# A decoder kernel on eight Trainium2 cores: self-attention values by full-width matmuls; in the narrow cross-attention offsets on GpSimd, a bias row in bf16 parts, values by head parity

## The chip, the cores and the metric

One Trainium2 chip, eight cores, each running the same program on its own order of the sequences. The metric is the device time of the slowest core in microseconds (us). Engines are named as in the profile: PE is TensorE (PEld its weight loads), DVE is VectorE, ACT is ScalarE, POOL is GpSimd, SP is SyncE, which issues the loads.

## The reference, cut to what matters

The kernel computes two decoder layers over x of 128 sequences x 64 tokens x 128 features. The change touches the first two blocks of layer 0, which every core computes for all 64 tiles of 128 tokens (two sequences):

```python
x = x + _L0_attn_ref(_layernorm(x), Wq, Wkv, Wout, bout, rel_emb)
#   16 heads of 64; one key and one value head shared by all; sim + bias, causal softmax
#   out = einsum('bhij,bjd->bhid', attn, v); out @ Wout + bout
x = x + _L0_xattn_ref(_layernorm(x), ctx, mask, Wq, bq, Wk, bk, Wv, bv, Wo, bo)
#   16 heads of 8; scores = q.k * scale + mask; softmax; out @ Wo.T + bo
```

After them come an 8-bit feed-forward, two narrow self-attentions, a wide cross-attention and a last linear part, which stay as they are.

## The kernel before, in words

Each block is a function with a program of its own for every engine. Within a function the order of work is written as a list of (lag, piece) pairs given to `skewed`: step u of the loop runs each piece on tile u - lag, in the order of the list, so several tiles are in flight and the order on an engine is fixed. Waits are semaphore counts: `after(eng, sem, t, back)` waits until the step of tile t - back is done.

**Wide self-attention** (`wide_self_attention`). Per tile DVE and POOL make the layer norm's scale and offset, ACT applies them (L704), PE transposes the tile into the PSUM bank `misc` (L596), ACT copies the high f16 half to `xT` (L698, `turned`) and DVE subtracts it from PSUM for the low half (L773, `xT_low`). Products are made of three f16 terms (`PARTS`). PE's order in a step is: scores of tile u-4 (L640), transposition u-2 (L596), first half of the queries u-3 (L622), probabilities times values u-8 (L663), keys and values u-3 (L604, L608), second half of the queries (L622), transposed probabilities u-7 (L649), output product u-8 (L676, L679). The keys wait for `xlo_done` of the next tile as well, since the transposition shares their bank. The values need both sequences of the tile on both halves of the partitions, so L608 makes each 64 x 64 block twice, once for each half (u), in 12 matmuls with 64 stationary and 64 moving columns.

The softmax goes over four engines: DVE adds the bias (L780, twice), takes the maximum (L787); POOL subtracts it (L874); ACT takes the exponential (L726); DVE sums (L792), inverts (L798); POOL multiplies (L880). DVE's order in a step: statistics (L762, L768), residual (L811), sums of u-6, `xT_low` of u-2, inverse of u-6, bias of u-4, low half of the output (L803) of u-8, maximum of u-4. ACT's order: apply u-1, exponential u-5, `turned` u-2, queries, output parts u-8 (L739, L740), keys and values (L711), queries, probabilities u-7 (L733).

**Narrow cross-attention** (`narrow_cross_attention`). PE's order in a step: `attend` u-8 (32 small records for the numerators, L1319, 16 for the denominators, L1323), `output` u-9 (L1346, and L1347, which adds the bias row as a product over one partition), `scores` u-3 (L1302), `turn` u-1 (transposition, L1277), `project` u-2 (queries L1288, keys L1289, values L1290), `turn_probs` u-6 (L1334). `turn` of tile u-1 waits for `o_done` of tile u-8, which DVE gives in the same step: `normalise` (reciprocal of the denominators L1444, product L1447) reads the bank that `turn` writes.

DVE's order in a step: statistics of u (L1414, L1417) and of the feed-forward's norm, u-10 (L1458), `offset` u-1 (L1424), `offset_ffn` u-11 (L1472), `normalise` u-8, aggregate (L1465), residual u-9 (L1452), in one step of four a maximum over four tiles (L1480), mask and maximum of the scores u-3 (L1433, L1438). POOL: `shift` u-4 (L1506), `rsqrt` u (L1517, L1522), `blocks` u-2 (L1529, the keys spread over blocks). ACT: apply u-1 (L1397), `apply_ffn` (L1404), exponential u-5 (L1382), `turned` (L1358), keys and queries u-2 (L1365, L1367), `values` u-2 (L1375, four copies of 64 partitions x 64), probabilities u-6 (L1390).

Of the kernel before, what the change touches and what calls it, by code (L numbers as in the profile page):

```python
# [16 lines left out]
BF16 = mybir.dt.bfloat16  # L17
# [5 lines left out]
P = 128  # L23
D = 128
# [508 lines left out]
def wide_self_attention(k):  # L533
# [8 lines left out]
    with ExitStack() as ctx:  # L542
        sb, ps, sem = allocator(nc, ctx, "sa")
        norm = new_norm(nc, ctx, "sa")
        xT = sb("xT", [P, 2, 2, P], F16)
# [16 lines left out]
        xhi_done, xlo_done = sem("xT_high"), sem("xT_low")  # L562
# [17 lines left out]
        with nc.Block() as block:  # L580
# [8 lines left out]
            def _(pe):  # L589
# [9 lines left out]
                def key_value(t, ring):  # L599
                    s = t % 2  # L600
                    pe.wait_ge(xlo_done, min(t + 2, NT))
                    after(pe, x_done, t, 6)
                    for n, (a, b) in enumerate(PARTS):
                        pe.matmul(k_psum, k["a_wkk2"][:, a, :], xT[:, s, b, :], start=n == 0, stop=n == 2)  # L604
                    for i in range(2):
                        for n, (a, b) in enumerate(PARTS):
                            for u in range(2):
                                last = pe.matmul(v_psum[u * S:(u + 1) * S, i * DH:(i + 1) * DH], xT[:, s, b, i * S:(i + 1) * S],  # L608
                                                 k["a_wv2"][:, a, :], start=n == 0, stop=n == 2)
                    last.then_inc(kv_psum, 1)  # L610


                def queries(half):
                    def piece(t, ring):
                        s = t % 2
                        after(pe, xlo_done, t)
                        if 2 * t + half > 0:
                            pe.wait_ge(q_done, 2 * t + half)
                        for c in range(4):
                            ch = 4 * half + c  # L620
                            for n, (a, b) in enumerate(PARTS):
                                last = pe.matmul(qq[:, c * P:(c + 1) * P], k["a_wq2"][:, a, ch * P:(ch + 1) * P], xT[:, s, b, :],  # L622
                                                 start=n == 0, stop=n == 2)
                        last.then_inc(q_psum, 1)
                    return piece
# [66 lines left out]
            def _(act):  # L692

                def turned(t, ring):
                    after(act, norm["xT_psum"], t)
                    after(act, q_psum, t, 2, per=2)
                    after(act, kv_psum, t, 2)
                    act.activation(xT[:, t % 2, 0, :], xT_psum, ACT.Copy).then_inc(xhi_done, 1)  # L698
# [58 lines left out]
            def _(dve):  # L757
# [13 lines left out]
                def xT_low(t, ring):  # L771
                    after(dve, xhi_done, t)
                    dve.tensor_tensor(xT[:, t % 2, 1, :], xT_psum, xT[:, t % 2, 0, :], ALU.subtract).then_inc(xlo_done, 1)  # L773
# [436 lines left out]
def narrow_cross_attention(k):  # L1210
# [7 lines left out]
    with ExitStack() as ctx:  # L1218
        sb, ps, sem = allocator(nc, ctx, "ca")
        stats, ff_stats, xn = sb("stats", [P, 2, 6]), sb("ff_stats", [P, 2, 6]), sb("xn", [P, 2, D])  # L1220
        mv, ve, rstd, ff_off = sb("mv", [P, 2, 2, 2]), sb("ve", [P, 2, 2]), sb("rstd", [P, 2, 2]), sb("ff_off", [P, 2])
# [16 lines left out]
        off = sb("off", [P, 2])  # L1238
# [13 lines left out]
        y_psum, x_done, off_done = sem("y_psum"), sem("x"), sem("offset")  # L1252

        with nc.Block() as block:
# [15 lines left out]
            def _(pe):  # L1270
# [9 lines left out]
                def project(t, ring):  # L1280
# [5 lines left out]
                    after(pe, v_done, t, 1, per=4)  # L1286
# [3 lines left out]
                    pe.matmul(m2[:, 2 * P:3 * P], contextT[:, s, :], k["c_wv"][:, :], start=True, stop=True).then_inc(qkv_psum, 1)  # L1290
# [15 lines left out]
                def attend(t, ring):  # L1306
# [3 lines left out]
                    after(pe, v_done, t, per=4)  # L1310
# [28 lines left out]
                def output(t, ring):  # L1339
# [5 lines left out]
                    pe.wait_ge(v_done, 4 * min(t + 7, NT))  # L1345
                    pe.matmul(m2[:, 3 * P:4 * P], oT[:, s, :], k["c_wo"][:, :], start=True, stop=False)  # L1346
                    pe.matmul(m2[:, 3 * P:4 * P], k["ones"][0:1, :], k["c_row"][0:1, :], start=False, stop=True).then_inc(y_psum, 1)  # L1347
# [4 lines left out]
            def _(act):  # L1352
# [40 lines left out]
                def apply(t, ring):  # L1393
# [3 lines left out]
                    act.activation(xn[:, s, :], tile_of(X, t), ACT.Identity, bias=off[:, s:s + 1],  # L1397
# [12 lines left out]
            def _(dve):  # L1410

                def measure(t, ring):
# [3 lines left out]
                    after(dve, rstd_done, t, 2)  # L1416
# [51 lines left out]
                def offset_ffn(t, ring):
                    s = ring % 2
                    after(dve, rstd_done, t + FF_LAG)  # L1470
                    after(dve, ff_normed, t, 2)
                    dve.tensor_scalar(ff_off[:, s:s + 1], mv[:, s, 1, 0:1], rstd[:, s, 1:2], -1.0,  # L1472
                                      ALU.mult, ALU.mult).then_inc(ff_off_done, 1)
# [24 lines left out]
                skewed(dve, NT, [(0, measure), (10, measure_ffn), (1, offset), (11, offset_ffn), (8, normalise), (10, aggregate_ffn), (9, residual), (12, largest_ffn), (3, softmax), (0, zero), (2, head_columns)], 8)  # L1498

            @block.gpsimd  # L1500
            def _(pool):
# [7 lines left out]
                def rsqrt(step):  # L1509
# [12 lines left out]
                    pool.tensor_tensor(rstd[:, s, kinds], ve[:, s, kinds], k["neg_half"][:, 0:width], ALU.pow).then_inc(rstd_done, 1)  # L1522

# [761 lines left out]
```

## Time and profile before

| | |
|---|---|
| median of 3 runs | 1090.65 us (1089.0 to 1091.93) |
| the profiled execution | 1089.45 us |
| its span on the slowest core | 1087.7 us |
| spans of the eight cores | 1082.9 to 1087.7 us |
| granted TensorE clock, mean of each core | 0.956 to 0.961 |
| busy share over the span: PE, DVE, ACT, POOL | 88%, 78%, 74%, 67% |

Busy shares are means over all the stages. The wide self-attention takes some 18 to 479 us of the span, a short preparation follows, and the narrow cross-attention runs from 486 to about 815 us. A matmul's busy time is its latency; many are in flight together, so what one costs is read from the starts of those that follow each other. The 1.75 us between span and time lie outside the instructions.

### The profile page before, as it was taken

The numbers are of one execution on the slowest core, as the hardware profiler recorded it, in microseconds if no ns is written. First come the engines' busy times: TensorE is split into PE (matmuls) and PEld (weight loads), VectorE is DVE, ScalarE is ACT, GpSimd is POOL, SyncE is SP. The second block draws the span as 40 slices with busy tenths as digits, with TensorE's granted clock in tenths as the row PEclk, the third lists the DMA queues.
The fourth block names the chain that finished last, engine by engine and source line by source line (L and its number), as shares of the span: only waits on it lengthen the run. The fifth ranks groups of instructions, "written<-read, shape, count | busy, mean of one in ns | idle before, by whom it ended". The sixth has DMA issues, their size and how long they took to land. (4 is left out here: it accounts for less than half of the span.)

```text
span 1087.7 us, 44361 instructions; the slowest of 8 cores (1082.9 to 1087.7 us)
## 1 busy us (share of the span) xinstructions
PE 956.5 (88%) x17617; PEld 750.9 (69%) x17617; DVE 847.9 (78%) x1978; ACT 802.9 (74%) x1910; POOL 726.7 (67%) x808
## 2 busy tenths in 40 slices
PE   4799999999999999976999999999987664997795
PEld 3688888888888888754766667666662222786684
DVE  2677777777777787746999999999983998764794
ACT  2577888877777777636898998989966973885673
POOL 2677888877777777628877777777755512993342
PEclk9999999999999999996999999999997996899898
DMA  6600000000000000000001000010000000000000
GB/s 150 174 15 4 3 4 2 4 3 4 3 3 3 3 3 3 3 8 21 25 22 25 21 25 23 24 24 21 24 3 1 1 1 0 2 2 2 2 4 21
DMA packets 38831, 18.68 MB, mean 17 GB/s; under 512 B 16291, under 2 KB 38118, under 8 KB 38630
## 3 DMA queue, kind: packets, MB, share of 16 engines
q1 hardware_dynamic: 38196, 15.79, 5.9%
q8 instruction: 144, 2.36, 0.9%
q14 instruction: 57, 0.47, 0.2%
q10 hardware_dynamic: 434, 0.07, 0.0%
HBM read 15.32 MB, written 0.52 MB: 15 GB/s over the span
## 5 line engine op out<-in xcount | busy, mean ns | idle before, releaser
L874 POOL TENSOR_TENSOR sa_sc<-sa_sc,sa_mx 128x1024 f32<-128x1024 f32 x64 | 122.8, 1919 | 58.6 <-DVE sa_mx L787 58.6
L880 POOL TENSOR_TENSOR sa_sc<-sa_sc,sa_rs 128x1024 f32<-128x1024 f32 x64 | 121.7, 1902 | 39.3 <-DVE sa_rs L798 38.5
L1506 POOL TENSOR_TENSOR ca_sc<-ca_sc,ca_mx 128x1024 f32<-128x1024 f32 x64 | 121.7, 1901 | 6.8 <-DVE ca_mx L1438 6.7
L726 ACT ACTIVATE sa_sc<-sa_sc 128x1024 f32<-128x1024 f32 x64 | 67.7, 1057 | 72.7 <-POOL sa_sc L874 72.7
L622 PE MATMUL sa_qq<-sa_xT,w_a_wq 128*128 128x128 f16 x1536 | 109.9, 222 | 0.0
L622 PEld LDWEIGHTS sa_qq<-sa_xT,w_a_wq 128*128 128x128 f16 x1536 | 96.4, 101 | 3.6
L1529 POOL TENSOR_TENSOR ca_kz<-ca_kT,w_constant 128x512 f32<-128x512 f32 x64 | 66.7, 1043 | 43.5 <-ACT ca_kT L1365 43.3
L1433 DVE TENSOR_TENSOR ca_sc<-ca_ss,ca_mask 128x1024 f32<-128x1024 f32 x64 | 78.0, 1218 | 7.9 <-PE ca_ss L1302 7.4
L719 ACT ACTIVATE sa_qT<-sa_qq 128x512 f32<-128x512 f32 x128 | 76.5, 597 | 7.1 <-PE sa_qq L622 4.3
L1438 DVE TENSOR_REDUCE ca_mx<-ca_sc 128x16 f32<-128x1024 f32 x64 | 78.1, 1220 | 2.2
L780 DVE SCALAR_TENSOR_TENSOR sa_sc<-sa_ss,w_a_bias 128x512 f32<-128x512 f32 x128 | 78.4, 654 | 0.1
L640 PE MATMUL sa_ss<-sa_kv,sa_qT 64*64 64x64 f32 x4096 | 75.1, 222 | 3.1 <-ACT sa_qT L719 3.1
L787 DVE TENSOR_REDUCE sa_mx<-sa_sc 128x16 f32<-128x1024 f32 x64 | 77.4, 1210 | 0.1
L792 DVE TENSOR_REDUCE sa_sm<-sa_sc 128x16 f32<-128x1024 f32 x64 | 77.3, 1207 | 0.0
L640 PEld LDWEIGHTS sa_ss<-sa_kv,sa_qT 64*64 64x64 f32 x4096 | 66.4, 136 | 10.1 <-issue 4.0
L676 PE MATMUL sa_misc<-w_h,sa_oT 128*128 128x128 f32 x512 | 68.1, 276 | 4.5 <-DVE sa_oT L803 4.5
L1390 ACT ACTIVATE ca_pt<-ca_pp 128x512 f32<-128x512 f32 x128 | 69.4, 594 | 2.8 <-PE ca_pp L1334 1.2
L663 PE MATMUL sa_oo<-sa_pt,sa_kv 64*64 64x256 f32 x1024 | 70.0, 389 | 0.0
L733 ACT ACTIVATE sa_pt<-sa_pp 128x512 f32<-128x512 f32 x128 | 69.6, 596 | 0.3 <-PE sa_pp L649 0.3
L649 PE MATMUL sa_pp<-w_constant,sa_sc 128*128 128x128 f32 x512 | 67.6, 276 | 0.0
L1334 PE MATMUL ca_pp<-w_constant,ca_sc 128*128 128x128 f32 x512 | 67.1, 274 | 0.0
L1382 ACT ACTIVATE ca_sc<-ca_sc 128x1024 f32<-128x1024 f32 x64 | 67.0, 1047 | 0.0
(317 smaller groups left out, 2703.6 us busy)
## 6 DMA issues: line engine op xcount, KB each, us to landing
ca_contextT<-in_ctx_dram SPq DMA_DIRECT2D x64, 64.0 KB, 2.0
w_x<-in_x_dram SPq DMA_DIRECT2D x7, 512.0 KB, 8.5
ca_mask<-in_mask_BxSxS_ff_dram SPq DMA_DIRECT2D x64, 32.0 KB, 1.8
w_h<-in_L_attn_Wq_dram SPq DMA_DIRECT2D x1, 512.0 KB
w_h<-in_L_attn_Wout_dram SPq DMA_DIRECT2D x1, 512.0 KB
raw_x_wq<-in_L_xattn_Wq_dram SPq DMA_DIRECT2D x1, 512.0 KB
raw_x_wk<-in_L_xattn_Wk_dram SPq DMA_DIRECT2D x1, 512.0 KB
raw_x_wv<-in_L_xattn_Wv_dram SPq DMA_DIRECT2D x1, 512.0 KB
```

Of the source, the lines that this page charges most:

```text
L622: last = pe.matmul(qq[:, c * P:(c + 1) * P], k["a_wq2"][:, a, ch * P:(ch + 1) * P], xT[:, s, b, :], start=n == 0, stop=n == 2)
L640: last = pe.matmul(ss[e][i, ch * S:(ch + 1) * S], qT[r, s, ch, i], kv[r, ring, b, :], start=True, stop=True)
L663: last = pe.matmul(oo[u][e * DH:(e + 1) * DH, :].rearrange("p (m b i) -> p m b i", m=4, b=2)[:, :, b, :], kv[r, ring, 2 + b, :], pt[r, t % ...
L719: act.activation(qT[:, t % 2, 4 * half:4 * half + 4, :].rearrange("p c i -> p (c i)"), qq[:, :], ACT.Copy, scale=1.0 / W_SCALE).then_inc(q ...
L780: dve.scalar_tensor_tensor(out=sc[:, t % 4, e, :, :], in0=ss[e][:, :].rearrange("p (c j) -> p c j", j=S), scalar=scale, in1=k["a_bias"][:, ...
L787: dve.tensor_reduce(mx[:, t % 2, :], sc[:, t % 4, :, :, :].rearrange("p e c j -> p (e c) j"), AX.X, ALU.max).then_inc(max_done, 1)
L792: dve.tensor_reduce(sm[:, t % 2, :], sc[:, t % 4, :, :, :].rearrange("p e c j -> p (e c) j"), AX.X, ALU.add).then_inc(sum_done, 1)
L874: pool.tensor_tensor(v, v, bcast(mx[:, t % 2, :], 2, S), ALU.subtract).then_inc(shifted, 1)
L880: pool.tensor_tensor(v, v, bcast(rs[:, t % 2, :], 2, S), ALU.mult).then_inc(prob_done, 1)
L1433: dve.tensor_tensor(sc[:, ring % 4, :, :].rearrange("p (a h) j -> p a h j", a=4), ss[:, :, 0:256].rearrange("p a (h j) -> p a h j", j=S), ...
L1438: dve.tensor_reduce(mx[:, s, :], sc[:, ring % 4, :, :], AX.X, ALU.max).then_inc(max_done, 1)
L1506: pool.tensor_tensor(sc[:, ring % 4, :, :], sc[:, ring % 4, :, :], bcast(mx[:, s, :], 2, S), ALU.subtract).then_inc(shifted, 1)
```

## The change

In the wide self-attention the window `xT` gets 64 more columns, which repeat its first 64 (a DVE copy after `xT_low`, with a wait for it and a semaphore of its own). Six matmuls with 128 stationary columns, beginning at column 0 or 64, make the values of both halves at once; the second half of the partitions then holds the other sequence, which the index `2 + (b ^ u)` of the reader undoes.

In the narrow cross-attention both offsets go to POOL, behind `rsqrt`; the value product becomes four matmuls of 64 stationary and 64 moving columns, sorted by head parity, so that ACT copies in two pieces of 64 x 128 instead of four; and the bias row becomes three bf16 parts on 96 partitions, made once by seven DVE instructions, multiplied by ones over 32 in one bf16 matmul.

```diff
@@ wide_self_attention
-        xT = sb("xT", [P, 2, 2, P], F16)
+        xT = sb("xT", [P, 2, 2, P + S], F16)
...
+                    after(pe, turned_round, t)
                     for i in range(2):
                         for n, (a, b) in enumerate(PARTS):
-                            for u in range(2):
-                                last = pe.matmul(v_psum[u * S:(u + 1) * S, i * DH:(i + 1) * DH], xT[:, s, b, i * S:(i + 1) * S],
-                                                 k["a_wv2"][:, a, :], start=n == 0, stop=n == 2)
+                            last = pe.matmul(v_psum[:, i * DH:(i + 1) * DH], xT[:, s, b, i * S:i * S + P], k["a_wv2"][:, a, :],
+                                             start=n == 0, stop=n == 2)
...
-                                                 kv[r, ring, 2 + b, :], pt[r, t % 2, e, :, b * S:(b + 1) * S], start=True, stop=True)
+                                                 kv[r, ring, 2 + (b ^ u), :], pt[r, t % 2, e, :, b * S:(b + 1) * S], start=True, stop=True)
...
+                    after(dve, xlo_done, t)
+                    dve.tensor_copy(xT[:, t % 2, :, P:P + S], xT[:, t % 2, :, 0:S]).then_inc(turned_round, 1)
@@ narrow_cross_attention
-                    pe.matmul(m2[:, 2 * P:3 * P], contextT[:, s, :], k["c_wv"][:, :], start=True, stop=True).then_inc(qkv_psum, 1)
+                    for b in range(2):
+                        for r in range(2):
+                            at = 2 * P + b * 64
+                            last = pe.matmul(m2[r * 64:r * 64 + 64, at:at + 64].rearrange("p (n d) -> p n d", d=HD), contextT[:, s, b * 64:b * 64 + 64],
+                                             k["c_wv"][:, :].rearrange("p (n e d) -> p e n d", e=2, d=HD)[:, r, :, :], start=True, stop=True)
+                    last.then_inc(qkv_psum, 1)
...
-                    pe.matmul(m2[:, 3 * P:4 * P], k["ones"][0:1, :], k["c_row"][0:1, :], start=False, stop=True).then_inc(y_psum, 1)
+                    if t == 0:
+                        pe.wait_ge(row_split, 7)
+                    pe.matmul(m2[:, 3 * P:4 * P], row_ones[:, :], row_parts[:, :], start=False, stop=True).then_inc(y_psum, 1)
...
                     for r in range(2):
-                        for b in range(2):
-                            act.activation(vz[r * 64:r * 64 + 64, ring, b, :, :].rearrange("p c (q w) -> p (c q) w", q=2)[:, :, r * HD:r * HD + HD],
-                                           m2[b * 64:b * 64 + 64, 2 * P:3 * P].rearrange("p (n e d) -> p n e d", e=2, d=HD)[:, :, r, :],
-                                           ACT.Copy).then_inc(v_done, 1)
+                        rows = slice(r * 64, r * 64 + 64)
+                        act.activation(vz[rows, ring, :, :, :].rearrange("p b c (q w) -> p (b c q) w", q=2)[:, :, r * HD:r * HD + HD],
+                                       m2[rows, 2 * P:3 * P].rearrange("p (n d) -> p n d", d=HD), ACT.Copy).then_inc(v_done, 1)
...
-                def offset(t, ring):
-                    s = ring % 2
-                    after(dve, rstd_done, t)
-                    after(dve, xn_done, t, 2)
-                    dve.tensor_scalar(off[:, s:s + 1], mv[:, s, 0, 0:1], rstd[:, s, 0:1], -1.0,
-                                      ALU.mult, ALU.mult).then_inc(off_done, 1)
...
-                skewed(dve, NT, [(0, measure), (10, measure_ffn), (1, offset), (11, offset_ffn), (8, normalise), (10, aggregate_ffn), (9, residual), (12, largest_ffn), (3, softmax), (0, zero), (2, head_columns)], 8)
+                skewed(dve, NT, [(2, split_row), (0, measure), (10, measure_ffn), (8, normalise), (10, aggregate_ffn), (9, residual), (12, largest_ffn), (3, softmax), (0, zero), (2, head_columns)], 8)
...
+                    after(pool, rstd_done, step)
+                    if step < NT:
+                        pool.tensor_scalar(off[:, s, 0:1], mv[:, s, 0, 0:1], rstd[:, s, 0:1], -1.0, ALU.mult, ALU.mult).then_inc(off_done, 1)
+                    if step >= FF_LAG:
+                        pool.tensor_scalar(off[:, s, 1:2], mv[:, s, 1, 0:1], rstd[:, s, 1:2], -1.0, ALU.mult, ALU.mult).then_inc(ff_off_done, 1)
```

PE in the narrow cross-attention, one step in the middle of the stage. Before (a row's last figure is how many matmuls stand together; a shape is the output's):

```order
L1346 MATMUL ca_m<-w_c_wo,ca_oT 128x128
L1347 MATMUL ca_m<-w_c_row,w_ones 128x128
L1302 MATMUL ca_ss<-ca_kz,ca_qT 64x256 x8
L1277 MATMUL ca_m<-w_constant,ca_xn 128x128
L1288 MATMUL ca_m<-ca_xT,w_c_wq 128x128
L1289 MATMUL ca_m<-ca_contextT,w_c_wk 128x128
L1290 MATMUL ca_m<-w_c_wv,ca_contextT 128x128
L1334 MATMUL ca_pp<-w_constant,ca_sc 128x128 x8
```

Now:

```order
L1356 MATMUL ca_m<-w_c_wo,ca_oT 128x128
L1359 MATMUL ca_m<-ca_row_parts,ca_row_ones 128x128
L1312 MATMUL ca_ss<-ca_kz,ca_qT 64x256 x8
L1282 MATMUL ca_m<-w_constant,ca_xn 128x128
L1293 MATMUL ca_m<-ca_xT,w_c_wq 128x128
L1294 MATMUL ca_m<-ca_contextT,w_c_wk 128x128
L1298 MATMUL ca_m<-w_c_wv,ca_contextT 64x64 x4
L1344 MATMUL ca_pp<-w_constant,ca_sc 128x128 x8
```

The order is the same; the values are four narrow matmuls between two wide ones, and the bias row is another matmul at the same place.

DVE in the wide self-attention, one step. Before:

```order
L792 TENSOR_REDUCE sa_sm<-sa_sc 128x16
L773 TENSOR_TENSOR sa_xT<-sa_misc,sa_xT 128x128
L798 RECIPROCAL sa_rs<-sa_sm 128x16
L780 SCALAR_TENSOR_TENSOR sa_sc<-sa_ss,w_a_bias 128x512 x2
L803 SCALAR_TENSOR_TENSOR sa_oT<-sa_oo,sa_oT 128x512
L787 TENSOR_REDUCE sa_mx<-sa_sc 128x16
```

Now:

```order
L794 TENSOR_REDUCE sa_sm<-sa_sc 128x16
L773 TENSOR_TENSOR sa_xT<-sa_misc,sa_xT 128x128
L775 COPY sa_xT<-sa_xT 128x2x64
L800 RECIPROCAL sa_rs<-sa_sm 128x16
L782 SCALAR_TENSOR_TENSOR sa_sc<-sa_ss,w_a_bias 128x512 x2
L805 SCALAR_TENSOR_TENSOR sa_oT<-sa_oo,sa_oT 128x512
L789 TENSOR_REDUCE sa_mx<-sa_sc 128x16
```

The copy stands between the low half and everything that DVE does for the scores.

## Rows read from the trace of the kernel before

**Rows 1.** Busy time of each engine by stretch, core 1: us busy (xinstructions), granted clock, DMA
```profile
50.00:450.00 400.00, 399.75 (x8673) 344.06 (x8676) 308.41 (x610) 304.57 (x615) 311.07 (x360) 1.00 0.02 5
520.00:780.00 260.00, 244.26 (x4442) 179.85 (x4431) 253.61 (x600) 233.76 (x641) 205.22 (x219) 1.00 0.09 23
```
**Rows 2.** Timeline of PE, self-attention: start, busy us, engine, line, operation, shapes, [idle before]
```profile
251.62 0.34 PE L604 MATMUL sa_misc<-sa_xT,w_a_wkk 128*128 128x128 f16 x3
251.89 0.38 PE L608 MATMUL sa_misc<-w_a_wv,sa_xT 128*64 128x64 f16 x12
252.20 0.84 PE L622 MATMUL sa_qq<-sa_xT,w_a_wq 128*128 128x128 f16 x12
...
258.47 0.34 PE L604 MATMUL sa_misc<-sa_xT,w_a_wkk 128*128 128x128 f16 x3
```
**Rows 3.** Timeline of DVE, POOL and ACT, self-attention, the same cycle
```profile
250.69 0.29 DVE L773 TENSOR_TENSOR sa_xT<-sa_misc,sa_xT 128x128 f16<-128x128 f32 x1 [0.59 <-ACT sa_xT L698]
251.60 0.68 DVE L780 SCALAR_TENSOR_TENSOR sa_sc<-sa_ss,w_a_bias 128x512 f32<-128x512 f32 x1
252.44 0.69 DVE L803 SCALAR_TENSOR_TENSOR sa_oT<-sa_oo,sa_oT 128x512 f16<-128x512 f32 x1 [0.17 <-ACT sa_oT L739]
254.34 1.90 POOL L874 TENSOR_TENSOR sa_sc<-sa_sc,sa_mx 128x1024 f32<-128x1024 f32 x1 [0.81 <-DVE sa_mx L787]
256.28 1.06 ACT L726 ACTIVATE sa_sc<-sa_sc 128x1024 f32<-128x1024 f32 x1 [1.23 <-POOL sa_sc L874]
257.24 0.26 ACT L698 ACTIVATE sa_xT<-sa_misc 128x128 f16<-128x128 f32 x1
```
**Rows 4.** Timeline of DVE in the preparation: two short copies
```profile
479.41 0.16 DVE L475 COPY w_f_sg<-prep_fscale 128x3 f32<-128x3 f32 x1
479.48 0.16 DVE L476 COPY w_f_su<-prep_fscale 128x3 f32<-128x3 f32 x1
```
**Rows 5.** Instructions of L1444 in the cross-attention: ns min/median/max, first and last start
```profile
L1444 DVE RECIPROCAL ca_rden<-ca_m x59: 943/947/959, 515.8 to 795.8; 128x128 f32<-128x128 f32 x59
```
**Rows 6.** Timeline of DVE, cross-attention
```profile
626.43 0.20 DVE L1424 TENSOR_SCALAR ca_off<-ca_mv,ca_rstd 128x1 f32<-128x1 f32 x1
...
626.66 0.95 DVE L1444 RECIPROCAL ca_rden<-ca_m 128x128 f32<-128x128 f32 x1
627.64 0.29 DVE L1447 TENSOR_TENSOR ca_oT<-ca_m,ca_rden 128x128 f32<-128x128 f32 x1
...
628.11 0.68 DVE L1480 TENSOR_REDUCE w_largest_x<-w_h 128x1 f32<-128x512 f32 x1
628.70 1.22 DVE L1433 TENSOR_TENSOR ca_sc<-ca_ss,ca_mask 128x1024 f32<-128x1024 f32 x1
```
**Rows 7.** Timeline of PE, cross-attention
```profile
624.45 1.04 PE L1334 MATMUL ca_pp<-w_constant,ca_sc 128*128 128x128 f32 x8
...
625.89 0.62 PE L1323 MATMUL ca_m<-ca_pt,ca_vo 128*32 128x128 f32 x16
...
626.86 0.48 PE L1347 MATMUL ca_m<-w_c_row,w_ones 1*128 1x128 f32 x2
627.27 0.69 PE L1302 MATMUL ca_ss<-ca_kz,ca_qT 32*64 32x256 f32 x16
628.08 0.30 PE L1277 MATMUL ca_m<-w_constant,ca_xn 128*128 128x128 f32 x1
...
628.94 0.39 PE L1290 MATMUL ca_m<-w_c_wv,ca_contextT 128*128 128x128 f32 x2
629.16 1.04 PE L1334 MATMUL ca_pp<-w_constant,ca_sc 128*128 128x128 f32 x8
```
**Rows 8.** Timeline near the end of the stage, where DVE waits for PE
```profile
790.55 0.62 PE L1323 MATMUL ca_m<-ca_pt,ca_vo 128*32 128x128 f32 x16
...
791.24 0.96 DVE L1444 RECIPROCAL ca_rden<-ca_m 128x128 f32<-128x128 f32 x1 [0.25 <-PE ca_m L1323]
```
**Rows 9.** Timeline of POOL, self-attention: an offset there
```profile
257.12 0.26 POOL L867 TENSOR_SCALAR sa_off<-san_mv,san_rstd 128x1 f32<-128x1 f32 x1
```

More of the change, by code:

```diff
@@ L561, in wide_self_attention @@
         oo = [ps("oo0"), ps("oo1")]
-        xhi_done, xlo_done = sem("xT_high"), sem("xT_low")
+        xhi_done, xlo_done, turned_round = sem("xT_high"), sem("xT_low"), sem("xT_turned_round")
         q_psum, q_done, kv_psum, kv_done, off_done = sem("q_psum"), sem("q"), sem("kv_psum"), sem("kv"), sem("offset")
@@ L621, in piece @@
                             for n, (a, b) in enumerate(PARTS):
-                                last = pe.matmul(qq[:, c * P:(c + 1) * P], k["a_wq2"][:, a, ch * P:(ch + 1) * P], xT[:, s, b, :],
+                                last = pe.matmul(qq[:, c * P:(c + 1) * P], k["a_wq2"][:, a, ch * P:(ch + 1) * P], xT[:, s, b, 0:P],
                                                  start=n == 0, stop=n == 2)
@@ L697, in turned @@
                     after(act, kv_psum, t, 2)
-                    act.activation(xT[:, t % 2, 0, :], xT_psum, ACT.Copy).then_inc(xhi_done, 1)
+                    act.activation(xT[:, t % 2, 0, 0:P], xT_psum, ACT.Copy).then_inc(xhi_done, 1)
                 def apply(t, ring):
@@ L772, in xT_low @@
                     after(dve, xhi_done, t)
-                    dve.tensor_tensor(xT[:, t % 2, 1, :], xT_psum, xT[:, t % 2, 0, :], ALU.subtract).then_inc(xlo_done, 1)
+                    dve.tensor_tensor(xT[:, t % 2, 1, 0:P], xT_psum, xT[:, t % 2, 0, 0:P], ALU.subtract).then_inc(xlo_done, 1)
+                    after(dve, xlo_done, t)
+                    dve.tensor_copy(xT[:, t % 2, :, P:P + S], xT[:, t % 2, :, 0:S]).then_inc(turned_round, 1)
                 def bias(t, ring):
@@ L1285, in project @@
                     after(pe, k_done, t, 1)
-                    after(pe, v_done, t, 1, per=4)
+                    after(pe, v_done, t, 1, per=2)
                     after(pe, x_done, t, 7)
@@ L1309, in attend @@
                         pe.wait_ge(one, 4)
-                    after(pe, v_done, t, per=4)
+                    after(pe, v_done, t, per=2)
                     after(pe, p_done, t, per=2)
@@ L1396, in apply @@
                     after(act, xT_psum, t, 2)
-                    act.activation(xn[:, s, :], tile_of(X, t), ACT.Identity, bias=off[:, s:s + 1],
+                    act.activation(xn[:, s, :], tile_of(X, t), ACT.Identity, bias=off[:, s, 0:1],
                                    scale=rstd[:, s, 0:1]).then_inc(xn_done, 1)
@@ L1403, in apply_ffn @@
                     after(act, ff_off_done, t)
-                    act.activation(tile_of(k["H"], t), tile_of(X, t), ACT.Identity, bias=ff_off[:, s:s + 1],
+                    act.activation(tile_of(k["H"], t), tile_of(X, t), ACT.Identity, bias=off[:, s, 1:2],
                                    scale=rstd[:, s, 1:2]).then_inc(ff_normed, 1)
@@ L1415, in measure @@
                     after(dve, stats_done, t)
[L1416 removed]
+                    after(dve, off_done, t, 2)
                     dve.bn_aggr(mv[:, s, 0, :], stats[:, s, :]).then_inc(mv_done, 1)
[L1420 to L1425 removed]
                 def softmax(t, ring):
@@ L1463, in aggregate_ffn @@
                     after(dve, ff_stats_done, t)
-                    after(dve, rstd_done, t + FF_LAG, 2)
+                    after(dve, ff_off_done, t, 2)
                     dve.bn_aggr(mv[:, s, 1, :], ff_stats[:, s, :]).then_inc(ff_mv_done, 1)
[L1468 to L1473, printed above, removed]
                 def largest_ffn(t, ring):
@@ L1496, in head_columns, with split_row @@
                                 dve.memset(vo[e * 64:e * 64 + 64, q, at:at + HD], 1.0).then_inc(one, 1)
-                skewed(dve, NT, [(0, measure), (10, measure_ffn), (1, offset), (11, offset_ffn), (8, normalise), (10, aggregate_ffn), (9, residual), (12, largest_ffn), (3, softmax), (0, zero), (2, head_columns)], 8)
+                def split_row(t, ring):
+                    if t == 0:
+                        dve.memset(row_ones[:, :], 1.0 / 32).then_inc(row_split, 1)
+                        dve.tensor_copy(row_parts[:, :], k["c_row"][0:96, :]).then_inc(row_split, 1)
+                        dve.wait_ge(row_split, 2)
+                        dve.tensor_tensor(row_rest[:, 0, :], k["c_row"][0:96, :], row_parts[:, :], ALU.subtract).then_inc(row_split, 1)
+                        dve.wait_ge(row_split, 3)
+                        dve.tensor_copy(row_middle[:, :], row_rest[:, 0, :]).then_inc(row_split, 1)
+                        dve.wait_ge(row_split, 4)
+                        dve.tensor_tensor(row_rest[:, 1, :], row_rest[:, 0, :], row_middle[:, :], ALU.subtract).then_inc(row_split, 1)
+                        dve.tensor_copy(row_parts[32:64, :], row_middle[32:64, :]).then_inc(row_split, 1)
+                        dve.wait_ge(row_split, 5)
+                        dve.tensor_copy(row_parts[64:96, :], row_rest[64:96, 1, :]).then_inc(row_split, 1)
+                skewed(dve, NT, [(2, split_row), (0, measure), (10, measure_ffn), (8, normalise), (10, aggregate_ffn), (9, residual), (12, largest_ffn), (3, softmax), (0, zero), (2, head_columns)], 8)
             @block.gpsimd
```

11 lines of the change are left out of this document (7 added, 4 removed).

## The prediction

> **What bounds the kernel now.** I read busy time by stretch first, then one cycle of each stage on the timelines, then waits. In the wide self-attention PE is busy throughout, at a granted clock of 1.00 [rows 1], and its cycle repeats every 6.85 us (251.62 to 258.47) [rows 2]. That makes PE the bound, though a second chain runs close behind it. Maximum on DVE, shift on POOL, exponential on ACT, then ACT's copy of the transposed tile, then DVE's low half, and DVE's own queue from there back to the maximum: this closes on itself once a cycle, and the only wait in it that is not for another link is before L803, where DVE sits for ACT's output part [rows 3]. The second L780 starts at 251.60 and is busy for 0.68; DVE starts an instruction about 0.08 before the last one's end (the copies of 0.16 start 0.07 apart [rows 4]). L803 could so start at 252.20 and starts at 252.44: the slack is 0.24, at least the 0.17 shown. This chain alone takes 6.61, at most 6.68.
>
> In the narrow cross-attention DVE is busy 98% [rows 1]. Its reciprocals start 4.83 apart in the mean ((795.8 - 515.8) / 58) [rows 5]. One cycle in four holds L1480, worth 0.59 (628.11 to 628.70) [rows 6], so an ordinary one takes 4.68. Here too a second loop is close. The transposition L1277 waits for the product L1447 of its own step; PE then runs projections, transposed probabilities and numerators and denominators, and the reciprocal waits for those. Piece by piece: L1447 to L1277 0.44 [rows 6, 7], L1277 to L1334 1.08, L1334 to L1323 1.44 [rows 7], L1323 to L1444 0.69 where DVE really waits [rows 8] (0.77 in this cycle [rows 6, 7]), L1444 to L1447 0.98 [rows 6]. Sum 4.63, just 0.05 under DVE's 4.68.
>
> **The change, part by part.** *Self-attention values.* From L604's start to the queries' is 0.58, of which three matmuls of 0.06 are the keys [rows 2]; the values take the other 0.41. Their twelve are six pairs 0.03 apart (0.38 less a latency of 0.20, over eleven, is 0.016 each), so some 0.23 of the 0.41 is the change of tile size before and behind them. Six full-width ones without it take 0.03 each if 128 columns load behind 64 moving ones, 0.06 each if not, as the queries with 128 moving columns do (0.84 less 0.22 over eleven) [rows 2]. I take 0.03, since the moving columns set the queries' pace too: PE's cycle falls by 0.23, or by 0.05 at the other end, to 6.62 (6.80).
> The Trainium skill ("TensorE: Matmul & The Clock Gate", LDWEIGHTS) has a load cost its columns divided by 1.2 ns, 107 ns for 128 columns; by it the six would take 0.64 and PE's cycle would grow by 0.23. The trace disagrees, with twelve such f16 loads in 0.68.
>
> *The copy behind the low half.* It waits for L773's end (0.29, and 0.04 for the semaphore, as POOL's end at 256.24 to ACT's 256.28 [rows 3]), then holds DVE for 0.07 (the three-element copies [rows 4]) to 0.21 (what L773 itself holds). Before, the next instruction came 0.21 after L773's start. It so adds 0.19 to 0.33; I take 0.22, near the short copies, as both sides are SBUF and 16 bit. It stands in the second chain, ahead of inverse, bias and maximum: 6.61 + 0.22 = 6.83 (6.80 to 7.01). **This, not PE, sets the new cycle.** The gain is 0.02 to 0.03 a cycle, over 57 cycles 1.5 us, not the 0.23 x 57 = 13 us of PE alone. PE's new wait on `turned_round` costs nothing: it asks for tile t, and `xlo_done` of tile t+1, which comes later on DVE, is asked for ahead of it; PE's 0.2 of idle time moves ahead of L604.
>
> *Offsets to POOL.* DVE loses 0.23 a cycle (626.43 to 626.66) [rows 6]: 4.45, and 5.04 with L1480. POOL gains two of 0.26 [rows 9] and one wait of about 0.08: its 205.22 of 260 us are 3.81 a cycle [rows 1], so 4.4 now, under every other bound. The offset is needed one step later, so no wait comes of it.
>
> *Narrow values.* From L1290 to L1334 is 0.22 [rows 7]. Four matmuls in two passes, eight passes of 64 columns, pairs of them together, are four times 0.055 = 0.22 again. But two changes of tile size are new. The row's product to the scores takes 0.41 with 0.21 of moving, so one such edge costs 0.20 there [rows 7]; in the self-attention an edge costs about 0.12 [rows 2]. Added are 0.24 to 0.40; I take 0.30, since a narrow load is short on one side and a transposition's on the other. All of it lies in the loop, between L1277 and L1334: **4.63 + 0.30 = 4.93** (4.87 to 5.03). Were the passes not paired, 0.2 more.
> The Trainium skill ("TensorEngine Tiling (Array Packing)", Key Properties) says that a change of tiling mode drains TensorE; it speaks against this part of the change and for the wide values, and both edges of rows 2 agree. Without a drain the loop would stay at 4.63 and DVE's 4.45 and 5.04 would give 4.73 a cycle.
>
> *Bias row.* One bf16 pass without an edge instead of two f32 passes with two saves some 0.36 of PE (0.41 to 0.05) [rows 7]. It lies between denominators and L1277, where PE already waits for L1447, so it is worth nothing until the transpositions are over: about four steps at the end, where PE has no such wait, -1.4 us. The seven DVE instructions that make the row fall in step 2, while DVE waits for the first scores: nothing (1.5 us without that cover). *ACT's two copies instead of four* give ACT some 0.4; nobody waits for it.
>
> *First steps.* The first five go PE, ACT, POOL in turn; values later by 0.30 each: +1.5 us.
>
> **Sum.** An ordinary cycle is the larger of 4.93 and 4.45, one with L1480 the larger of 4.93 and 5.04: (3 x 4.93 + 5.04) / 4 = 4.96, against 4.83. Over 56 cycles +7.2 us. Self-attention -1.5, first and last steps +0.1. Against the profiled 1089.45 (span 1087.7 and 1.75 around it) 1095.2; the median of the runs lies 1.2 above the profiled one, so 1096.
>
> **The rivals.** *A: both stages get what their busiest engine saves.* For it: PE at 100% and DVE at 98% [rows 1]. Against it: the second chains, 0.24 and 0.05 behind. -13 and 56 x 0.23 = -13: 1064. Chance 0.06. *B: the self-attention follows PE*, because L803's slack is larger than I read or the copy nearly free: -13 there, +7 here: 1084. It needs the chain under 6.62, that is 0.2 less than my sum. 0.10. *C: the narrow edges cost under half*, 0.12 in all: loop 4.75, mean (3 x 4.75 + 5.04) / 4 = 4.82, nothing in the cross-attention; 1089 to 1090. For it: the edges' prices are inferred from neighbours. 0.24. *D: slower than forecast*: unpaired passes (5.13, +16) or a copy of 0.33 (7.01 would be +9; for instance where POOL and DVE meet on SBUF), 1104 to 1110. 0.14. *E: the wide matmuls don't run at 0.03* but at 0.06: PE 6.80 is still under 6.83, no other time. Were they at 0.107, PE would take 7.08 a cycle, +13: 1109, chance 0.02, counted in D; that is the load rule of the Trainium skill quoted above. The forecast, within 3 us of 1096: 0.46.
>
> That C or B and not the forecast decides hangs on one price, the two edges: the new time is above the old from about 0.15 on.
>
> **How the numbers follow.** A run of this kernel tells 0.3%, 3.3 us, from no change. Slower by more: D, and five sixths of the forecast, and a part of C: 0.54. Within: the rest of the forecast and most of C: 0.26. Faster: A, B and some of C: 0.20. The range leaves out A and half of D: 1083 to 1105.
>
> **What would show it.** Self-attention: PE's starts of L604 some 6.83 apart (6.62 is rival B, 6.85 and more my upper end); six value matmuls 0.03 apart; DVE's wait before the output's low half gone, and PE idle before L604. Cross-attention: DVE idle 0.4 to 0.5 before each ordinary reciprocal, waiting for the denominators, none in the fourth cycle; 0.5 from the values' start to L1334's successor and some 0.1 more ahead of it; reciprocals 4.93 and 5.04 apart; DVE's busy share down to about 93%; POOL's up to near 90% with no wait for it. I am wrong if the reciprocals stay under 4.75 apart, or if POOL or ACT ends the waits. A granted clock under 1.00 in these stretches, with PE idle more than before, would be a cause that I give no weight.

## The result and the profile after

The changed kernel takes 1098.36 us in the median against 1089.83 for the kernel before on the same chip: a ratio of 1.0068, with a 95% interval of 1.0051 to 1.0085. It is slower by more than the 0.3% that a measurement can tell. The forecast was 1096, in a range of 1083 to 1105. One of the changed kernel's four executions took 1152.2 us with a granted clock of 0.87 on four cores, and ratios here leave such executions out.

The means over the eight cores of the two profiled executions show in which stage that lies. The marks are the start of the first instruction of a kind: SA is the wide self-attention, from its first to its last numerator matmul; the cross-attention is cut at its first transposition and at the reciprocals number 1, 57 and 64.

| stretch, us | before | after | forecast difference | measured |
|---|---|---|---|---|
| SA, first to last numerators | 422.7 | 422.2 | -1.5 | -0.6 |
| cross-attention, to reciprocal 1 | 27.0 | 28.4 | +1.5 | +1.4 |
| reciprocal 1 to 57 | 270.9 | 278.1 | +7.2 | +7.2 |
| reciprocal 57 to 64 | 24.5 | 24.5 | -1.4 | 0.0 |

The rest moves by +0.1 before the first numerators, +0.1 between the two stages and -0.3 behind the last reciprocal. Together that is +8.0 in the mean span of a core, and +8.6 on the slowest. The self-attention's row is known to about a microsecond only: single cores lie between 420.7 and 422.7 after, and between 422.3 and 423.1 before.

First, busy time by stretch (core 6, the slowest), in the columns of [rows 1]:

```profile
50.00:450.00 400.00, 397.68 (x8311) 339.90 (x8311) 316.02 (x669) 295.67 (x615) 312.62 (x360) 1.00 0.02 5
520.00:780.00 260.00, 235.80 (x4595) 168.05 (x4595) 237.24 (x480) 211.85 (x522) 227.09 (x320) 1.00 0.09 23
```

In the cross-attention no engine is at its limit any more. DVE was busy 98% of the time and is now at 91%, PE went from 94% to 91%, and POOL rose from 79% to 87%. The time is longer although every bar but POOL's is shorter: the mark of a loop over several engines. The granted clock is 1.00 in both stretches, as before.

The timeline of PE in the self-attention, to be read against [rows 2]:

```profile
253.25 0.34 PE L604 MATMUL sa_misc<-sa_xT,w_a_wkk 128*128 128x128 f16 x3
253.42 0.34 PE L608 MATMUL sa_misc<-w_a_wv,sa_xT 128*128 128x64 f16 x6
253.60 0.83 PE L622 MATMUL sa_qq<-sa_xT,w_a_wq 128*128 128x128 f16 x12
254.27 1.04 PE L649 MATMUL sa_pp<-w_constant,sa_sc 128*128 128x128 f32 x8
255.25 1.16 PE L676 MATMUL sa_misc<-w_h,sa_oT 128*128 128x128 f32 x8
256.25 0.83 PE L679 MATMUL sa_misc<-w_a_wo,sa_oT 128*128 128x128 f16 x12
...
260.06 0.34 PE L604 MATMUL sa_misc<-sa_xT,w_a_wkk 128*128 128x128 f16 x3
```

From L604 to the queries is 0.35 now, where it was 0.58: the 0.23 are won, and six value matmuls follow each other 0.03 apart. Still the cycle is 6.81 (253.25 to 260.06) and not 6.62. The other engines' timelines show why, against [rows 3]:

```profile
252.78 0.29 DVE L773 TENSOR_TENSOR sa_xT<-sa_misc,sa_xT 128x128 f16<-128x128 f32 x1 [1.06 <-ACT sa_xT L698]
253.11 0.20 DVE L775 COPY sa_xT<-sa_xT 128x128 f16<-128x128 f16 x1
253.22 0.25 DVE L800 RECIPROCAL sa_rs<-sa_sm 128x16 f32<-128x16 f32 x1
253.38 1.22 DVE L782 SCALAR_TENSOR_TENSOR sa_sc<-sa_ss,w_a_bias 128x512 f32<-128x512 f32 x2
254.52 0.68 DVE L805 SCALAR_TENSOR_TENSOR sa_oT<-sa_oo,sa_oT 128x512 f16<-128x512 f32 x1
255.12 1.21 DVE L789 TENSOR_REDUCE sa_mx<-sa_sc 128x16 f32<-128x1024 f32 x1
...
256.41 1.90 POOL L876 TENSOR_TENSOR sa_sc<-sa_sc,sa_mx 128x1024 f32<-128x1024 f32 x1 [0.54 <-DVE sa_mx L789]
258.34 1.06 ACT L726 ACTIVATE sa_sc<-sa_sc 128x1024 f32<-128x1024 f32 x1 [1.70 <-POOL sa_sc L876]
259.30 0.26 ACT L698 ACTIVATE sa_xT<-sa_misc 128x128 f16<-128x128 f32 x1
```

The instruction behind the low half stood here in the kernel before, 0.21 after it:

```profile
250.90 0.24 DVE L798 RECIPROCAL sa_rs<-sa_sm 128x16 f32<-128x16 f32 x1
```

Now the copy L775 starts 0.33 behind the low half, and the next instruction another 0.11 later: 0.44 where it was 0.21, so 0.23 more. The wait before the output's low half (L803 before, L805 now) is gone. From the maximum at 255.12 through shift, exponential, ACT's copy, low half and copy (259.92) to the next maximum (261.93, 6.81 later) nothing waits for anything outside this chain. PE now waits for it, at a place that the list of waits names (engine, what waits, for what; us in total, times, longest; window 200 to 440, 35 cycles):

```profile
PEld sa_misc L676 <- DVE sa_oT L805: 6.8, 35, 0.5
```

This wait of the weight load, 0.19 a cycle, is for L805. It was forecast ahead of L604, and stands at L676: the eight matmuls start 0.98 behind L649 where it was 0.88, and take 1.00 to L679 where it was 0.89. The same list has 14.2 us of weight loads waiting for L773 ahead of L604, but that delays nothing: L604's matmul starts 1.03 behind L663 in both kernels.

In the cross-attention the timeline of PE, against [rows 7], and the reciprocals of DVE, against [rows 6]:

```profile
627.78 0.22 PE L1359 MATMUL ca_m<-ca_row_parts,ca_row_ones 96*128 96x128 bf16 x1
627.93 0.69 PE L1312 MATMUL ca_ss<-ca_kz,ca_qT 32*64 32x256 f32 x16
629.02 0.30 PE L1282 MATMUL ca_m<-w_constant,ca_xn 128*128 128x128 f32 x1 [0.40 <-DVE ca_oT L1450]
629.36 0.46 PE L1293 MATMUL ca_m<-ca_xT,w_c_wq 128*128 128x128 f32 x2
629.66 0.39 PE L1294 MATMUL ca_m<-ca_contextT,w_c_wk 128*128 128x128 f32 x2
629.97 0.45 PE L1298 MATMUL ca_m<-w_c_wv,ca_contextT 128*64 128x64 f32 x8
630.36 1.09 PE L1344 MATMUL ca_pp<-w_constant,ca_sc 128*128 128x128 f32 x8
```
```profile
786.52 0.96 DVE L1447 RECIPROCAL ca_rden<-ca_m 128x128 f32<-128x128 f32 x1 [0.46 <-PE ca_m L1333]
791.47 0.96 DVE L1447 RECIPROCAL ca_rden<-ca_m 128x128 f32<-128x128 f32 x1 [0.42 <-PE ca_m L1333]
```

The keys' row of before, which [rows 7] leave out:

```profile
628.71 0.39 PE L1289 MATMUL ca_m<-ca_contextT,w_c_wk 128*128 128x128 f32 x2
```

From the values' start to the first transposition is 0.39 (630.36 - 629.97) where it was 0.22, and from the keys' start to the values' 0.31, where the trace of before has 0.22 to 0.23 (628.71 to 628.94). With 0.06 more between the first and second transposition the two edges (changes of tile size) come to about 0.31. Ordinary cycles take 4.94 (4.95 from 786.52 to 791.47), the one with the largest value (L1475) 5.03, and DVE waits some 0.42 for the denominators ahead of an ordinary reciprocal, and not at all ahead of the fourth. The row's product is 0.15 ahead of the scores instead of 0.41, and PE spends what it wins waiting for L1450 in front of L1282.

### The profile page after: what moved, and what is told of

It reads as the page before. It is cut to its first block and busy times, and to the rows that moved or that the text cites. A ratio compares the mean times of both kernels' runs of the same rounds, so it can differ in the third digit from the quotient of the medians.

```text
span 1096.3 us, 44050 instructions; the slowest of 8 cores (1092.8 to 1096.3 us)
## 1 busy us (share of the span) xinstructions
PE 949.4 (87%) x17553; PEld 736.6 (67%) x17553; DVE 843.0 (77%) x1921; ACT 775.1 (71%) x1782; POOL 759.4 (69%) x936
## 5 line engine op out<-in xcount | busy, mean ns | idle before, releaser
L1447 DVE RECIPROCAL ca_rden<-ca_m 128x128 f32<-128x128 f32 x64 | 61.1, 954 | 23.1 <-PE ca_m L1333 23.0
L676 PE MATMUL sa_misc<-w_h,sa_oT 128*128 128x128 f32 x512 | 74.0, 287 | 4.9 <-DVE sa_oT L805 4.8
L773 DVE TENSOR_TENSOR sa_xT<-sa_misc,sa_xT 128x128 f16<-128x128 f32 x64 | 18.6, 291 | 73.8 <-ACT sa_xT L698 73.8
L676 PEld LDWEIGHTS sa_misc<-w_h,sa_oT 128*128 128x128 f32 x512 | 61.9, 191 | 16.9 <-DVE sa_oT L805 16.9
L663 PE MATMUL sa_oo<-sa_pt,sa_kv 64*64 64x256 f32 x1024 | 70.0, 389 | 0.0
```

Source lines behind the costliest of these rows:

```text
L676: pe.matmul(y_psum_at, oT[:, s, m, :], k["a_wo"][:, 2 * m + 1, :], start=m == 0, stop=False)
```

## The experiments

Ratios are against the kernel before on the same chip. "Mean cycle" is the mean distance of reciprocals 9 to 57 over all cores; it is 4.85 before (three of 4.67 to 4.77 and one of 5.26) and 4.97 after (4.94 and 5.04). The self-attention's cycle is the distance of L604's starts.

**The change with wide values.**

```diff
-                    for b in range(2):
-                        for r in range(2):
...
-                    last.then_inc(qkv_psum, 1)
+                    pe.matmul(m2[:, 2 * P:3 * P], contextT[:, s, :], k["c_wv"][:, :], start=True, stop=True).then_inc(qkv_psum, 1)
```

> The changed kernel with the narrow cross-attention's values made as before (one product with 128 stationary columns, four copies on ACT); the rest of the change stays. Theory (the two changes of tile size lie in the loop oT - transposition - projections - transposed probabilities - denominators - reciprocal): that loop falls from 4.94 to about 4.64, DVE alone needs 4.43 and 5.04 in one cycle of four, so the reciprocals come 4.64 apart and 5.04 in the fourth, mean 4.74 against 4.97; -0.23 x 56 = -13 us against the changed kernel, some 5 us under the kernel before (ratio 0.995). Rival (the offsets on POOL are what delays the loop): ordinary cycles stay at 4.94, ratio 1.007.

Measured: 0.9947 (0.9931 to 0.9963), cycles 4.63 and 5.04, mean 4.73. The wait ahead of an ordinary reciprocal falls from 0.42 to 0.11, too little to be shown in brackets:

```profile
623.56 0.96 DVE L1443 RECIPROCAL ca_rden<-ca_m 128x128 f32<-128x128 f32 x1
...
627.83 0.26 DVE L1457 BATCH_NORM_STATS2 ca_ff_stats<-w_x 128x6 f32<-128x128 f32 x1
628.20 0.96 DVE L1443 RECIPROCAL ca_rden<-ca_m 128x128 f32<-128x128 f32 x1
...
633.23 0.94 DVE L1443 RECIPROCAL ca_rden<-ca_m 128x128 f32<-128x128 f32 x1
```

Taking back this one part turns the change from 0.7% slower to 0.5% faster.

**The narrow values alone**, put into the kernel before (the same lines the other way round).

> The kernel before with nothing but the narrow cross-attention's values changed (four products of 64 x 64, two copies on ACT). Theory: loop 4.63 + 0.30 = 4.93, DVE alone 4.67 and 5.26; cycles of 4.93 and 5.26 in the fourth, mean 5.01 against 4.83, +10 us (ratio 1.009), more than the whole change costs. Rival (the offsets on POOL): 4.83 stays, ratio 1.000, or a little under it from ACT's shorter copies.

Measured: 1.0108 (1.0093 to 1.0123), cycles 4.94 and 5.27, mean 5.02. The ordinary cycle is the same 4.94 whether or not DVE has been relieved, which is what a loop over PE does. By the ratios it costs some 12 us where DVE still has its offsets (0.0108 x 1090), and 13 us in the change (0.0121 x 1090), where it also hides what the offsets would give.

**The offsets alone on POOL**, in the kernel before.

```diff
+                    if step < NT:
+                        pool.tensor_scalar(off[:, s, 0:1], mv[:, s, 0, 0:1], rstd[:, s, 0:1], -1.0, ALU.mult, ALU.mult).then_inc(off_done, 1)
...
-(10, measure_ffn), (1, offset), (11, offset_ffn), (8, normalise)
+(10, measure_ffn), (8, normalise)
```

> The kernel before with nothing but both offsets moved from DVE to POOL. Theory: DVE alone 4.43 and 5.03, so the loop through PE at 4.63 binds ordinary cycles: mean 4.73 to 4.76 against 4.83, -4 to -6 us (ratio 0.995), not the -13 us that DVE's own 0.23 a cycle would give. Rival (POOL's two instructions and their wait delay its keys or the offsets): ratio 1.000 or above.

Measured: 0.9943 (0.9926 to 0.996), cycles 4.63 and 5.04, mean 4.73, -5.9 us over 56 cycles. With DVE down to 4.45 the loop of 4.63 is bare and binds the ordinary cycles: of DVE's 0.23 they win 0.04 (one of the three 0.14), and only the fourth wins all of it. The first steps grow by 0.8 us.

**The bias row alone**, in the kernel before.

```diff
-                    pe.matmul(m2[:, 3 * P:4 * P], k["ones"][0:1, :], k["c_row"][0:1, :], start=False, stop=True).then_inc(y_psum, 1)
+                    pe.matmul(m2[:, 3 * P:4 * P], row_ones[:, :], row_parts[:, :], start=False, stop=True).then_inc(y_psum, 1)
```

> The kernel before with the bias row as bf16 parts and nothing else. Theory of the prediction: the shorter last matmul is off every loop while the loops hold (cycles as before, mean 4.83), and shows in the last four steps alone, minus 0.3 to minus 1.4 us: a ratio of 0.9987 to 0.9997. Rival (the last steps are set by VectorE, as the changed kernel's tail of 24.6 us beside 24.5 before suggests): 1.000, no change in any stage. Second rival (the bias row was in the loop): the cycle falls by 0.2 and the ratio is 0.990.

Measured: 1.0001 (0.9992 to 1.001). The sum is nil, but not for the reason forecast. The 56 cycles lose 1.9 us (the 4.77 that stood in one of four cycles becomes 4.67; which loop gives that is open), the last seven 0.4, and the first steps grow by 1.9. The timeline there shows the row made ahead of the statistics and the offset of a tile that ACT and PE are waiting for:

```profile
490.57 0.17 DVE L1505 MEMSET ca_row_ones<- 96x128 bf16 x1
...
492.21 0.29 DVE L1419 BATCH_NORM_STATS2 ca_stats<-w_x 128x6 f32<-128x128 f32 x1
...
492.64 0.18 DVE L1429 TENSOR_SCALAR ca_off<-ca_mv,ca_rstd 128x1 f32<-128x1 f32 x1
...
493.40 0.48 PE L1280 MATMUL ca_m<-w_constant,ca_xn 128*128 128x128 f32 x1 [2.29 <-ACT ca_xn L1402]
...
498.11 1.23 DVE L1438 TENSOR_TENSOR ca_sc<-ca_ss,ca_mask 128x1024 f32<-128x1024 f32 x1 [3.72 <-PE ca_ss L1305]
```

The seven take 1.64 (490.57 to 492.21). DVE does idle before the first scores, as the forecast said, but behind the row, not in front of it. The offset of the next tile comes later by the row, and the second transposition, which starts all that follows, waits 2.29 for it; in the kernel before it waits 0.75 (same core):

```profile
487.46 0.48 PE L1277 MATMUL ca_m<-w_constant,ca_xn 128*128 128x128 f32 x1 [0.75 <-ACT ca_xn L1397]
```

**The self-attention part alone**, with the old cross-attention.

> The kernel before with the self-attention's part of the change alone. Theory: cycle 6.81 against 6.85, -2 us (ratio 0.998), since what PE saves is spent as a wait ahead of L604. Rival (the self-attention's part adds to the slowdown, by the copy or by a later start): ratio 1.001 to 1.003.

Measured: 0.9985 (0.9975 to 0.9994), cycle 6.81; -1.2 us in the self-attention.

**The copy moved behind the maximum.**

```diff
+                def turn_round(t, ring):
                     after(dve, xlo_done, t)
                     dve.tensor_copy(xT[:, t % 2, :, P:P + S], xT[:, t % 2, :, 0:S]).then_inc(turned_round, 1)
...
-(8, outT_low), (4, row_max), (2, spread_bias)
+(8, outT_low), (4, row_max), (2, turn_round), (2, spread_bias)
```

> The changed kernel with the DVE copy that turns xT round moved from just behind the low half to behind the row maximum, still ahead of the value matmuls that read it. Theory (the copy lengthens the chain maximum - shift - exponential - copy of xT - low half - bias - maximum): the chain is back at 6.60 and the self-attention's cycle falls from 6.81 to 6.62, where PE and the chain are level; -0.19 x 57 = -11 us, ratio to before 0.997. Rival (the chain takes 6.8 by itself, or the wide matmuls gain nothing): 6.81 stays, ratio 1.007.

Measured: 0.9957 (0.9943 to 0.9971), cycle 6.61, the self-attention 410.4 us instead of 422.2. PE and DVE of that kernel, with the copy at 253.63, right behind the maximum:

```profile
250.89 0.34 PE L604 MATMUL sa_misc<-sa_xT,w_a_wkk 128*128 128x128 f16 x3
...
251.91 1.04 PE L649 MATMUL sa_pp<-w_constant,sa_sc 128*128 128x128 f32 x8
252.79 1.06 PE L676 MATMUL sa_misc<-w_h,sa_oT 128*128 128x128 f32 x8
253.69 0.83 PE L679 MATMUL sa_misc<-w_a_wo,sa_oT 128*128 128x128 f16 x12
...
257.50 0.34 PE L604 MATMUL sa_misc<-sa_xT,w_a_wkk 128*128 128x128 f16 x3
```
```profile
252.50 1.21 DVE L792 TENSOR_REDUCE sa_mx<-sa_sc 128x16 f32<-128x1024 f32 x1
253.63 0.18 DVE L778 COPY sa_xT<-sa_xT 128x128 f16<-128x128 f16 x1
```

The wide value matmuls, well placed, are worth 12 us; one instruction of 0.2 in the wrong place of DVE's queue hid that. PE's L676 starts 0.88 behind L649 here, not 0.98, and takes 0.90 to L679, not 1.00: PE's wait of 0.2 is gone. At 6.61 both the chain (6.61 without the copy) and PE (6.62) fit, so which of them binds here is not told apart.

**The edges doubled**: the wide key product between the two pairs of narrow value products, the same eight passes and four edges instead of two.

```diff
-                    pe.matmul(m2[:, P:2 * P], k["c_wk"][:, :], contextT[:, s, :], start=True, stop=True)
                     for b in range(2):
                         for r in range(2):
...
+                        if b == 1:
+                            pe.matmul(m2[:, P:2 * P], k["c_wk"][:, :], contextT[:, s, :], start=True, stop=True)
```

> The changed kernel with the wide key matmul put between the two pairs of narrow value matmuls, so that PE changes its tile size four times there and not twice; the same matmuls otherwise. Theory: two more edges of 0.12 to 0.20 in the loop, ordinary cycles of about 5.2 against 4.94, mean 5.2, +13 us against the changed kernel. Rival (it is the narrow matmuls themselves, four instead of one, that are slow): 4.94 stays.

Measured: 1121.6 us in a single execution, so without an interval, against 1090.5 for before; cycle 5.29 throughout. That is some 24 us over the change (1.0068 of 1090.5) where 13 were expected. The 56 cycles take 18 of it, as the ordinary one is at 5.29 and not at about 5.2, and the fourth, 5.04 before, is bound by the same loop; the first steps take 3. From L1293 on, PE does:

```profile
629.59 0.46 PE L1293 MATMUL ca_m<-ca_xT,w_c_wq 128*128 128x128 f32 x2
629.98 0.34 PE L1299 MATMUL ca_m<-w_c_wv,ca_contextT 128*64 128x64 f32 x4
630.25 0.49 PE L1296 MATMUL ca_m<-ca_contextT,w_c_wk 128*128 128x128 f32 x2
630.66 0.34 PE L1299 MATMUL ca_m<-w_c_wv,ca_contextT 128*64 128x64 f32 x4
630.93 1.09 PE L1345 MATMUL ca_pp<-w_constant,ca_sc 128*128 128x128 f32 x8
```

From L1293 to the first transposition is 1.34, against 1.00 in the change (629.36 to 630.36). Two more edges cost 0.34 with the number of matmuls unchanged, and the whole loop grows by just that. So the price is that of the edges, not of narrow matmuls. The Trainium skill says in "TensorEngine Tiling (Array Packing)", Key Properties, that a change of tiling mode drains TensorE. This run agrees in so far as each further change cost 0.17; it shows the cost, not the drain itself.

**The projections ahead of the turn.** I meant this to win back the 0.4 that PE waits in front of L1282, by doing the projections in it.

```diff
-(3, scores), (1, turn), (2, project), (6, turn_probs)]
+(3, scores), (2, project), (1, turn), (6, turn_probs)]
...
-(5, exponent), (1, turned), (2, queries_keys), (2, values), (6, probsT)]
+(5, exponent), (2, queries_keys), (2, values), (1, turned), (6, probsT)]
```

> The changed kernel with PE's projections (narrow values kept) moved ahead of the transposition in a step, and ACT's copies of keys, queries and values ahead of its copy of the transposed tile. Theory (what binds is the loop product of outputs - transposition - projections - transposed probabilities - numerators and denominators - reciprocal): the projections with their two edges leave the loop, which shrinks to about 3.8. Left are PE's own work, about 4.47 a cycle, POOL's, about 4.46, and DVE's, 4.43 and 5.04 in the fourth: mean about 4.6 to 4.7 against 4.97, -15 to -20 us against the changed kernel (ratio to before 0.988 to 0.993). Rival (the narrow values cost what they cost wherever they stand, since PE is the bound): 4.97 stays, ratio 1.007.

Measured: 1.0377 (1.0354 to 1.0401), cycle 5.58. Theory and rival both missed. One cycle of it, with two waits of PE that every step now has:

```profile
626.05 0.37 ACT L1377 ACTIVATE ca_kT<-ca_m,w_c_bk 128x128 f32<-128x128 f32 x1 [1.68 <-PE ca_m L1298]
...
627.15 0.28 ACT L1370 ACTIVATE ca_xT<-ca_m 128x128 f32<-128x128 f32 x1
...
627.68 0.65 PE L1329 MATMUL ca_m<-ca_pt,ca_vz 128*32 128x64 f32 x32 [0.55 <-ACT ca_xT L1370]
...
628.83 0.96 DVE L1447 RECIPROCAL ca_rden<-ca_m 128x128 f32<-128x128 f32 x1 [0.46 <-PE ca_m L1333]
...
630.52 0.46 PE L1293 MATMUL ca_m<-ca_xT,w_c_wq 128*128 128x128 f32 x2 [0.66 <-DVE w_x L1455]
...
631.64 0.37 ACT L1377 ACTIVATE ca_kT<-ca_m,w_c_bk 128x128 f32<-128x128 f32 x1 [1.53 <-PE ca_m L1298]
```

The projections have a guard of their own, `after(pe, x_done, t, 7)`: the residual of the same step, which comes even later than the product for which the turn waits. The turn used to cover it. And the turn's copy on ACT now stands behind keys, queries and values, while `attend` asks for it. The loop is reciprocal to L1293 1.69, to keys 1.12, to the turn's copy 1.10, to L1329 0.53, to the reciprocal 1.15: 5.59. I had moved the step past the wait that I saw and not asked what it waits for itself.

**All three edits together** (wide values, copy behind, projections first).

> The changed kernel with three edits together: wide values in the narrow cross-attention, the copy that turns xT round behind the row maximum, and the projections ahead of the transposition. Theory: self-attention 6.61 a cycle (-11.5 us against the changed kernel); cross-attention bound by POOL at about 4.46 and DVE at 4.43 and 5.04, mean 4.6 (-20 us): 1066 to 1070, ratio to before 0.979 to 0.982. Rival (one of the loops closes again somewhere else): not under 1074, ratio 0.985, what the first two edits give by themselves.

Measured: 1.0369 (1.0348 to 1.0389), far over what was expected; that a loop closes again elsewhere was the rival, and the loop is the one of the run above. The self-attention won its 12 us as alone, and the cross-attention's cycle was 5.79, 0.2 more than with narrow values. The old values are four copies on ACT, and in this order they stand in the loop, ahead of the turn's copy. Between the same places as above its pieces are 1.69, 0.95, 1.47, 0.53 and 1.15, which is 5.79. The piece from PE's projections to the keys is 0.17 shorter, with the edge gone, and the one to the turn's copy on ACT 0.37 longer.

**Wide values and the copy behind, order left alone.**

> The changed kernel with the wide value matmul and its four copies back in the cross-attention, and with the DVE copy of the self-attention moved behind the mask bias add and the row maxima; the order of turn and project is left alone. Theory (two separate loops, each with its own price): SA cycle 6.61, CA cycles three of 4.64 and one of 5.04 (mean 4.74), so both gains add: 1.0068 less 0.0121 (wide values) less 0.0111 (copy behind), a ratio of 0.984 (0.982 to 0.986), about 1073 us. Rival (the two gains share something, as the run with all three edits at 1131 us could suggest): a ratio over 0.988.

Measured: 0.9829 (0.9816 to 0.9841), 1070.78 us: the best version here, 19 us under before and, by the ratios, 26 under the change. The self-attention is at 410.1 us, the 56 cycles at 264.9, with reciprocals 4.63 and 5.04 apart as with wide values alone. The two gains add, as those of separate stages should.

## Why the prediction was right, and where it was off

- *The second chain sets the self-attention.* Right: 6.81 for the forecast 6.83. The copy's 0.22 was 0.23, and with the copy out of the way the cycle fell to PE's and the chain's 6.61. That rules out rival B, in which the self-attention follows PE.
- *The wide matmuls run at 0.03.* Right. They start 0.029 apart. The Trainium skill's rule in "TensorE: Matmul & The Clock Gate", LDWEIGHTS, gives 107 ns for a load of 128 columns; the trace agrees for the busy time of one load, 98 ns in the mean, but the loads overlap, as they too start 0.029 apart, and so that number does not set the pace here.
- *Where PE waits* was wrong: at L676 for the output's low half, not ahead of L604. The size, 0.2, was right, and the time does not depend on it.
- *The two edges* were the price on which the sign hung: forecast 0.30, measured 0.31 inside the change and 0.34 for two more. The prediction hangs rival B on this price too, but B turns on the copy. Rival C (under half) is out; so are the unpaired passes of rival D: the narrow records start in pairs 0.01 apart, and from the values' start to the transposition is 0.39 with an edge in it, under the 0.44 of eight passes one behind another.
- *The cycles* came out as 4.94 and 5.04 for 4.93 and 5.04. The step to the mean hides that before was 4.85, not 4.83, over these cycles; both errors are small beside the 3.3 us that a run can tell.
- *Offsets*: POOL took them without a wait in the loop, and the gain shows only in the fourth cycle, as forecast. Missed: the first steps pay 0.8 for them.
- *The row's making costs nothing* was wrong. By itself it costs 1.9 in the first steps. *The row is worth nothing in the loop* was wrong too, by 1.9 in the kernel before. In the change neither shows: the 56 cycles are bound elsewhere, and the first steps are 27.6 with wide values and the new row, 27.8 with the offsets alone and the old row. The first steps' +1.5 (measured +1.4) was right in sum, and partly by luck: put into the kernel before by themselves, the narrow values cost 1.3 there, the offsets 0.8 and the row 1.9, and taken out of the change the narrow values give back 0.8. Why the three overlap so is not shown.
- *The last steps* were off: -1.4 forecast, 0.0 measured. The last four intervals of the reciprocals did shrink, from 2.69, 2.82, 2.88 and 2.64 to 2.62, 2.64, 2.64 and 2.72, by 0.4 in all and not by the row's 0.36 each. The three ahead of them still hold the loop with its edges, 4.94, 4.87 and 4.05 after 4.62, 4.56 and 4.30, and give the 0.4 back.
- *The sum.* In the profiled executions the change costs 8.6 us for the forecast 5.8. The last steps (1.4) and the self-attention (0.9) make most of the difference.
- *The parts do not add.* The ratios of the four parts alone, less one, come to +0.4%; together they are +0.7%, since narrow values put the loop over DVE and so void what the offsets save.

## What to carry to other kernels

Where the busiest engine is near 100%, look for the second loop just under it and price an edit on that loop first: here it was 0.24 behind in one stage and 0.05 in the other, and it decided both. A tiny instruction that only feeds a later step belongs behind the critical instruction of its in-order queue; its place was worth 12 us here, and behind the maximum its 0.2 cost nothing that shows. Before a step is moved past a wait, list the guards of the step itself, and of the copies that follow it on other engines.

## What was not expected of the hardware

A change of tile size on TensorE cost 0.15 to 0.17 each with f32 operands, and part of it stands behind the edge: the second transposition record starts 0.17 after the first instead of 0.11. The reciprocal takes 957 ns in the median in the changed kernel and 947 before [rows 5], on the same shape. It is not the kernel that makes the difference. Both have both values: over all cores those that DVE had waited for took 956 to 959 in either, and the median of those that it started without a wait is 947 before and 940 in the change ([rows 5] go from 943 to 959). Why a wait ahead adds 0.01 to 0.02 is not known, and it is small against the rest.
